# Two-layer cross-attention and expert network: an earlier split of the queries' rows and more weight splitting on GpSimd

## The diff under test

The first layer's output weights (unit 3) go from plain to alone, unit 4 from plain to deep. The last context quarter is split in two halves of 361 columns, and the first keys take the tiles in the order 0, 2, 1, 3. The queries' rows are split ahead of the first four key tiles, and the value weights' split is divided around the queries' low half. The biases are loaded as two single rows ahead of the weights and handled early on ScalarE, one row straight into place. Unit 3's pieces come on GpSimd behind the bias's low half.

```diff
--- before.py
+++ after.py
@@ -119,8 +119,8 @@
 PIECE = UNIT // PIECES
 WAY = {n: "plain" for n in range(NS)}
 WAY.update({n: "pool" for n in [9]})
-WAY.update({n: "deep" for n in [5, 6, 7, 8, 41]})
-WAY.update({n: "alone" for n in [42, 43]})
+WAY.update({n: "deep" for n in [4, 5, 6, 7, 8, 41]})
+WAY.update({n: "alone" for n in [3, 42, 43]})
 POOLED = ("pool", "deep", "alone")
 
 
@@ -275,7 +275,7 @@
         biasF = V[:, EARLY_V0:EARLY_V0 + 3, :, :, :].rearrange("p t h s d -> p (t h s d)").bitcast(fp32)
         biasHi = hc[:, 1, :, :, :].rearrange("p s j t -> p (s j t)")[:, 0:3 * D]
 
-        BIAS_ROWS = 33
+        BIAS_ROWS = (0, 32)
         bias_rows = padB[:, :, :].rearrange("p s n -> p (s n)")
 
         psum = ctx.enter_context(nc.psum_tensor("psum", [P, 8, 512], fp32))
@@ -299,7 +299,7 @@
         ctx_in = [sem(f"ctx_in{c}") for c in range(C)]
         ctx_hi, ctx_lo, ctx_pad = sem("ctx_hi"), sem("ctx_lo"), sem("ctx_pad")
         x_in, small_in, rows_in, bias_in, by_expert_in = sem("x_in"), sem("small_in"), sem("rows_in"), sem("bias_in"), sem("by_expert_in")
-        const_set, bias_hi, bias_lo = sem("const_set"), sem("bias_hi"), sem("bias_lo")
+        const_set, warmed, bias_hi, bias_lo = sem("const_set"), sem("warmed"), sem("bias_hi"), sem("bias_lo")
         pad_set, gates_pad = sem("pad_set"), sem("gates_pad")
         ln_chain = [sem(f"ln_chain{n}") for n in range(4)]
         ln_var = [sem(f"ln_var{n}") for n in range(4)]
@@ -360,6 +360,18 @@
                 return u if u < 4 else J_BANK + u % 2
             return u % 3
 
+        FIRST_KEYS = (0, 2, 1, 3)
+
+        def key_turn(layer, u):
+
+            return FIRST_KEYS.index(u) if layer == 0 and u < 4 else u
+
+        def context_parts(c):
+
+            if c < C - 1:
+                return [slice(0, NK)]
+            return [slice(0, HALF_K), slice(HALF_K, NK)]
+
         def unit_ready(eng, n, k=PIECES - 1):
 
             if WAY[n] == "plain":
@@ -439,10 +451,11 @@
                 if c == 1:
                     sp.dma_start(x[0:TQ, :], a["x"]).then_inc(x_in, 16)
             sp.dma_start(small[:, :], a["small"]).then_inc(small_in, 16)
+            for row in BIAS_ROWS:
+                sp.dma_start(biasF[row:row + 1, :], a["qkv_bias"].partition_broadcast(1)).then_inc(bias_in, 16)
             load(1)
             load(2)
             load(3)
-            sp.dma_start(biasF[0:BIAS_ROWS, :], a["qkv_bias"].partition_broadcast(BIAS_ROWS)).then_inc(bias_in, 16)
             for i in range(12):
                 stack_k(0, i)
             sp.dma_start(rowc[0:TQ, :], a["rows"].partition_broadcast(TQ)).then_inc(rows_in, 16)
@@ -495,7 +508,7 @@
             def bias_low():
 
                 pool.wait_ge(const_set, 1)
-                pool.wait_ge(bias_hi, 2)
+                pool.wait_ge(bias_hi, 3)
 
                 pool.wait_ge(pad_set, 1)
                 nc.gpsimd.tensor_tensor(bias_rows[32:33, :], biasF[32:33, :], biasHi[32:33, :], ALU.subtract).then_inc(bias_lo, 1)
@@ -514,6 +527,7 @@
             pool.wait_ge(q_lo[0], 1)
             pads()
             bias_low()
+            pool_lows(pieces_of(3, 3))
             pool_lows(ATT0_PIECES)
             norm_root(1)
             pool.wait_ge(ffn_used, 2 * NSTEPS)
@@ -542,7 +556,8 @@
             def keep_warm(n, bank):
 
                 for _ in range(n):
-                    mm(psum[:, bank, :], ones[:, :], padB[:, 0, :], start=True, stop=True)
+                    last = mm(psum[:, bank, :], ones[:, :], padB[:, 0, :], start=True, stop=True)
+                return last
 
             def rows_transpose(bank, done):
                 for c in range(C):
@@ -561,7 +576,9 @@
                 for c in range(C):
                     unit_ready(pe, ATT_UNIT[0][0], c)
                     pe.wait_ge(ctx_lo, c + 1)
-                    for u in range(C):
+                    for u in range(C) if c < C - 1 else FIRST_KEYS:
+                        if c == C - 1 and u == 1:
+                            pe.wait_ge(ctx_lo, C + 1)
                         cols = slice(u // 2 * P, (u // 2 + 1) * P)
                         ks = slice(u % 2 * HALF_K, (u % 2 + 1) * HALF_K)
                         ins = three(psum[:, u, 0:HALF_K], [tuple(att_w(0, 0, s, c)[:, cols] for s in range(2))],
@@ -838,7 +855,7 @@
                     ins.then_inc(y1_ps, 1)
 
             pe.wait_ge(const_set, 1)
-            keep_warm(10, J_BANK)
+            keep_warm(10, J_BANK).then_inc(warmed, 1)
             first_keys()
             norm_transpose(0)
             keys(0, 4)
@@ -934,20 +951,17 @@
 
             def bias_high():
 
-                act.wait_ge(bias_in, 16)
-                nc.scalar.activation(biasHi[0:BIAS_ROWS, :], biasF[0:BIAS_ROWS, :], copy, scale=W_SCALE).then_inc(bias_hi, 1)
+                act.wait_ge(bias_in, 32)
+                act.wait_ge(warmed, 1)
+                nc.scalar.activation(biasHi[32:33, :], biasF[32:33, :], copy, scale=W_SCALE).then_inc(bias_hi, 1)
+                nc.scalar.activation(bias_rows[0:1, :], biasF[0:1, :], copy, scale=W_SCALE).then_inc(bias_hi, 1)
 
             def bias_scale():
                 act.wait_ge(bias_hi, 1)
-                nc.scalar.activation(biasF[0:BIAS_ROWS, :], biasF[0:BIAS_ROWS, :], copy, scale=W_SCALE).then_inc(bias_hi, 1)
-
-            def bias_row():
-                act.wait_ge(bias_hi, 1)
-                act.wait_ge(const_set, 1)
-                nc.scalar.activation(bias_rows[0:1, :], biasHi[0:1, :], copy).then_inc(bias_hi, 1)
+                nc.scalar.activation(biasF[32:33, :], biasF[32:33, :], copy, scale=W_SCALE).then_inc(bias_hi, 1)
 
             def keys_high(layer, u):
-                act.wait_ge(k_ps[layer], u + 1)
+                act.wait_ge(k_ps[layer], key_turn(layer, u) + 1)
                 if layer == 1 and u % 4 == 0:
                     act.wait_ge(kst_in[0][u // 4], 16 * 12)
                 ks = slice(u % 2 * HALF_K, (u % 2 + 1) * HALF_K)
@@ -1060,24 +1074,24 @@
             for c in range(C):
                 split([(0, c)])
                 act.wait_ge(ctx_in[c], 16)
-                nc.scalar.activation(ctxH[:, 0, c, 0:NK], ctxF[:, c, :], copy).then_inc(ctx_hi, 1)
+                for ks in context_parts(c):
+                    nc.scalar.activation(ctxH[:, 0, c, ks], ctxF[:, c, ks], copy).then_inc(ctx_hi, 1)
+            bias_high()
             split(pieces_of(1, 1))
-            for u in range(4):
+            norm_high(0)
+            for u in FIRST_KEYS:
                 keys_high(0, u)
-            norm_high(0)
-            split(pieces_of(2, 2))
             keys_high(0, 4)
+            split(pieces_of(2, 2)[:2])
             keys_high(0, 5)
+            split(pieces_of(2, 2)[2:])
             queries_high(0)
-            bias_high()
+            bias_scale()
             keys_high(0, 6)
             stacked_out(0)
-            bias_scale()
             keys_high(0, 7)
-            split(pieces_of(3, 3))
             for t in range(EARLY_V0):
                 vals_high(0, t)
-            bias_row()
             attend(0)
             for u in range(2 * C):
                 keys_high(1, u)
@@ -1194,7 +1208,7 @@
                 low(xT[:, cs, 1, :], half_out(half), 1.0, xT[:, cs, 0, :]).then_inc(ot_lo[layer], 1)
 
             def keys_low(layer, u):
-                dve.wait_ge(k_hi[layer], u + 1)
+                dve.wait_ge(k_hi[layer], key_turn(layer, u) + 1)
                 ks = slice(u % 2 * HALF_K, (u % 2 + 1) * HALF_K)
                 low(KT[:, 1, u // 2, ks], psum[:, key_bank(layer, u), 0:HALF_K], UNSCALE, KT[:, 0, u // 2, ks]).then_inc(k_lo[layer], 1)
 
@@ -1385,25 +1399,26 @@
             dve.wait_ge(const_set, 1)
             for c in range(C):
                 split([(0, c)])
-                dve.wait_ge(ctx_hi, c + 1)
-                v.tensor_tensor(ctxH[:, 1, c, 0:NK], ctxF[:, c, :], ctxH[:, 0, c, 0:NK], ALU.subtract).then_inc(ctx_lo, 1)
+                for k, ks in enumerate(context_parts(c)):
+                    dve.wait_ge(ctx_hi, c + k + 1)
+                    v.tensor_tensor(ctxH[:, 1, c, ks], ctxF[:, c, ks], ctxH[:, 0, c, ks], ALU.subtract).then_inc(ctx_lo, 1)
                 if c == 1:
                     norm_statistics(0, 0)
                 if c == 2:
                     norm_rows(0)
             pick_columns()
             split(pieces_of(1, 1))
-            for u in range(4):
+            norm_low(0)
+            for u in FIRST_KEYS:
                 keys_low(0, u)
-            norm_low(0)
-            split(pieces_of(2, 2))
             keys_low(0, 4)
+            split(pieces_of(2, 2)[:2])
             keys_low(0, 5)
             queries_low(0)
+            split(pieces_of(2, 2)[2:])
             keys_low(0, 6)
             stacked_out(0)
             keys_low(0, 7)
-            split(pieces_of(3, 3))
             for t in range(EARLY_V0):
                 vals_low(0, t)
             attend(0)
```

## What the kernel has to compute

```python
x = x + L0_xattn(layernorm(x), ctx, w_q, w_k, w_v, w_o)        # 16 heads of 32, 722 keys, no bias
x = x + L0_ffn(layernorm(x), gate_w, balance_bias, w1, w2)     # 8 experts of 1024, top 2 by sigmoid score
x = x + L1_xattn(layernorm(x), ctx, ctx, Wq,bq, Wk,bk, Wv,bv, Wo,bo)
x = x + L1_ffn(layernorm(x), Wg, ln_scale, ln_bias, W1,b1, W2,b2)   # 8 experts of 128, top 1, gelu

def xattn(query, ctx):                                         # both layers
    q, k, v = query @ w_q.T, ctx @ w_k.T, ctx @ w_v.T          # heads split off
    attn = softmax(einsum('bqhd,bkhd->bhqk', q, k) / sqrt(32))
    return einsum('bhqk,bkhd->bqhd', attn, v).reshape(B, T_q, 512) @ w_o.T
```

## The kernel as it stood

| | |
|---|---|
| time, median of 3 runs | 273.24 us (272.74 to 274.56) |
| profiled execution, time | 273.43 us |
| its span, slowest core | 271.7 us (the eight cores: 265.6 to 271.7 us) |
| TensorE matmul busy | 229.2 us (84%) |
| VectorE busy | 212.5 us (78%) |
| ScalarE busy | 192.4 us (71%) |
| GpSimd busy | 71.6 us (26%) |
| chain that ended last | TensorE 54%, VectorE 28%, DMA 5%, issue 5%, ScalarE 5% |

### Profiler output for the unedited kernel

One profiled execution on the slowest core, in us unless ns is written; L12 is line 12 of the kernel. 1 busy time (PEld: TensorE's weight loads), 2 busy tenths in 40 slices (PEclk: granted clock), 3 DMA queues, 4 the chain that ended last, 5 costly groups with the idle time before them and its releaser, 6 DMA issues.

```text
span 271.7 us, 7060 instructions; the slowest of 8 cores (265.6 to 271.7 us)
## 1 busy us (share of the span) xinstructions
PE 229.2 (84%) x2936; PEld 171.8 (63%) x2936; DVE 212.5 (78%) x383; ACT 192.4 (71%) x388; POOL 71.6 (26%) x88
## 2 busy tenths in 40 slices
PE   6587999869679799699887798999989798788894
PEld 2255545548467456699887777789946476564582
DVE  4559485887786988989999999894969799965531
ACT  4338866989995655888888878793983799872330
POOL 1100420079999400000000000000039999100000
PEclk9999999995977979999999999999999999999999
DMA  7994599944433599998999999999698000000001
GB/s 170 312 319 150 124 239 232 318 169 168 146 128 111 169 327 276 238 324 286 314 300 333 328 329 320 339 323 326 165 330 221 0 0 2 4 0 2 0 2 30
DMA packets 10214, 53.48 MB, mean 197 GB/s; under 512 B 1649, under 2 KB 1777, under 8 KB 4678
## 3 DMA queue, kind: packets, MB, share of 16 engines
q1 hardware_dynamic: 10182, 53.03, 64.0%
HBM read 48.39 MB, written 0.20 MB: 179 GB/s over the span
## 4 chain that ended last, share of the span: by engine, by line
PE 54%; DVE 28%; DMA 5%; issue 5%; ACT 5%; SPq 2%; POOL 0%; POOLq 0%; ACTq 0%; DVEq 0%
PE psum L538 42%; DVE W L1143 7%; DVE shared L1143 6%; DVE negmax L1226 5%; DMA stage<-in_wq 5%; PE psum L660 5%; DVE KT L1143 2%; PE psum L672 2%; PE psum L648 1%; ACT W L918 1%; PE psum L636 1%; ACT shared L988 1%; DVE bst L1167 1%; SPq L438 1%; DVE xT L1143 1%
## 5 line engine op out<-in xcount | busy, mean ns | idle before, releaser
L918 ACT ACTIVATE W<-stage 128x512 f16<-128x512 f32 x124 | 69.0, 622 | 12.2 <-DMA stage<-in_w 4.5
L1143 DVE SCALAR_TENSOR_TENSOR W<-stage,W 128x512 f16<-128x512 f32 x104 | 70.9, 744 | 7.7 <-ACT W L918 7.7
L487 POOL TENSOR_TENSOR W<-stage,W 128x512 f16<-128x512 f32 x32 | 39.1, 1226 | 2.3
L508 POOL TENSOR_TENSOR rstd<-ve,mhalf 100x1 f32<-100x1 f32 x4 | 2.6, 655 | 136.8 <-DVE ve L1175 119.4
L538 PE MATMUL psum<-ctxH,W 128*128 128x361 f16 x192 | 33.5, 327 | 4.8 <-DVE ctxH L1389 4.3
L538 PE MATMUL psum<-xT,W 128*128 128x100 f16 x720 | 34.9, 207 | 2.7 <-DVE xT L1143 1.8
L660 PE MATMUL psum<-small,shared 100*128 100x100 f32 x192 | 26.8, 282 | 12.0 <-DVE shared L1143 10.0
L538 PEld LDWEIGHTS psum<-xT,W 128*128 128x128 f16 x720 | 33.5, 97 | 3.7 <-issue 3.2
L660 PEld LDWEIGHTS psum<-small,shared 100*128 100x128 f32 x192 | 21.1, 156 | 20.7 <-issue 18.2
L1226 DVE TENSOR_REDUCE negmax<-psum 100x1 f32<-100x722 f32 x32 | 28.8, 902 | 6.8 <-PE psum L648 6.8
L538 PE MATMUL psum<-W,ctxH 128*128 128x512 f16 x144 | 32.9, 379 | 0.5 <-DVE V L1143 0.5
(11 more groups left out here) (137 smaller groups left out, 307.7 us busy)
## 6 DMA issues: line engine op xcount, KB each, us to landing
stage<-in_w SPq DMA_DIRECT2D x36, 1024.0 KB, 8.2
Kst<-KT SPq DMA_DIRECT2D x48, 90.2 KB, 7.3
stage<-in_wq SPq DMA_DIRECT2D x2, 1024.0 KB, 11.1
stage<-in_wv SPq DMA_DIRECT2D x2, 1024.0 KB, 12.1
stage<-in_wo SPq DMA_DIRECT2D x2, 1024.0 KB, 11.9
shared<-in_ctx SPq DMA_DIRECT2D x4, 361.0 KB, 7.7
stage<-in_wk SPq DMA_DIRECT2D x4, 256.0 KB, 6.3
stage<-in_wk SPq DMA_DIRECT2D x1, 1024.0 KB, 13.1
```

Of the source, the lines that this page charges most:

```text
L487: nc.gpsimd.tensor_tensor(out[:, 1, :], src, out[:, 0, :], ALU.subtract).then_inc(lo_pool, 1)
L918: nc.scalar.activation(out[:, 0, :], src, copy, scale=W_SCALE)\
L1143: return v.scalar_tensor_tensor(out, src, scale, high, ALU.mult, ALU.subtract)
```

## Timing with the edit

New time over old: 0.9946, so faster.

The changed kernel takes 272.57 us (median of 21 runs) against 273.85 us for the kernel before in the same rounds (median of 21). The ratio is 0.9946, with a 95% interval of 0.9925 to 0.9967: 1.5 us less, between 0.9 and 2.1. The forecast was 2.7 us less, so the change is real and goes the way that was forecast, at little more than half the size. Ratios and mean spans in this text leave out slow runs (a die at a lower clock, or over 1.5% above the fastest of the kernel), and the profiled execution of the changed kernel is itself among the long ones, so what it alone shows is not laid to the change.

A forecast was written before the change was run, and what follows sets the result against it. The prediction took a chain through ScalarE, VectorE and TensorE to bound the front, GpSimd to pace later stage buffers, and TensorE the experts. Gains of 1.4 + 0.5 + 1.5 - 0.7 = 2.7 us gave 270.5 us, range 267.5 to 273.3.

The forecast's parts named there:

- front: Start of the kernel: queries' low half ahead of four key tiles removes TensorE's 1.76 us wait; 1.4 us at first value product.
- value tiles: First value tile: VectorE loses its 4.22 us split of the output weights, for which TensorE waits about 0.5 us.
- VectorE relieved in attention: Attention: VectorE loses four low halves of unit four, two on the chain with 1.20 us, a third close; about 1.5 us.
- stage buffers late in the tail: Tail of attention: units twelve and thirteen are asked for earlier than they land, which takes 0.7 us off the gain.
- passed on by the expert stage: Experts' stage: bound by TensorE, so it passes on the summed gain of 2.7 us.
- a pacer that the change doesn't speed up: GpSimd reaches unit five at about 54.5 us as before, no sooner, and sets when later stage buffers come free.
- Its added work: GpSimd: some 10 us for the output weights and 1.8 us for each of four pieces, 17.7 us in all.

The follow-up runs named there:

- the front alone: Changed kernel with unit three again split by ScalarE and VectorE, unit four's low halves again on VectorE; 271.82 us against 273.11 us for the kernel before, ratio 0.9972.
- GpSimd's share alone: Kernel before, its front unchanged, with GpSimd splitting the output weights alone and taking unit four's low halves; 273.37 us against 273.11 us, ratio 1.0021.

## Review

### Why the prediction was right in its direction and too large

The forecast was 2.7 us less, as 1.4 (front) + 0.5 (value tiles) + 1.5 (VectorE relieved in attention) - 0.7 (stage buffers late in the tail), all of it passed on by the expert stage. The time fell by 1.5 us (ratio 0.9946, 0.9925 to 0.9967). **The main cause of the gain is the rebuilt front: it brings the expert stage 2.1 us earlier, alone or with the rest. The step that failed is the work taken off VectorE and given to GpSimd (the output weights, and the low halves of unit four), which the forecast had at 0.5 + 1.5 - 0.7 = 1.3 us: it added 0.0 us at the start of the experts, 107.4 us with it and without it.** The front was worth more than its 1.4 us, so the two misses in part cancel, and the direction does not speak for the whole sum.

**The front: right.** With the queries' rows ahead of the first key tiles the queries' product lost its wait of 1.76 us, and the first value product starts 1.6 us earlier over the cores, where 1.4 us was forecast. With the front alone and GpSimd's share undone it is 1.7 us, and the kernel took 271.82 against 273.11 us (ratio 0.9972, 0.9940 to 1.0004; the mean span of the eight cores 1.6 us less, give or take 0.4). No run tells which part of the front did how much of it.

**The value tiles: the size about right, the reason wrong.** From the first value product to the second head the lead grows from 1.6 to 2.3 us; 0.5 us was forecast. The same growth came with the front alone (1.7 to 2.35 us), where VectorE still splits the output weights. So it is not owed to taking that split away, as the forecast had it. That the earlier biases made it (the kernel before has a 1.47 us copy of the bias row on ScalarE behind the early value tiles, and the changed one none) fits the rows, and no run tried it alone. With GpSimd's share alone 0.4 us became 1.1 us, so either does it, and they don't add.

**VectorE relieved in attention: 0.9 us and not 1.5, and it did not last.** 1.5 us was forecast from the low halves of unit four on the chain. Measured between the second and the 15th head: the lead grows by 0.9 us in the changed kernel (2.3 to 3.2) and by none with the front alone (2.35). The growth falls on the sixth and seventh heads (5.6 us for the two before and with the front alone, 4.8 us in the changed kernel). Behind them a head takes 2.5 us in all of these kernels, with ScalarE busy 10.0 of 10 us from 60 to 70 us in each, so VectorE's relief is worth nothing there.

**The tail of attention: a loss was named, its size and its cause were not.** 0.7 us was taken off for weights that land late. Measured, 1.1 us of the lead goes between the 15th head and the experts, and with it all that GpSimd's share had won: with the front alone the lead is 2.35 us at the 15th head and 2.1 us at the experts. Three more traces with the whole change enter the experts at 107.0 to 107.7 us, so this is no chance of one execution. The loads of units twelve and thirteen land 1.9 and 1.4 us earlier than before, and ScalarE waits 0.3 to 1.3 us for a load near 95 us on four of eight cores, but no load stands on the chain of waits there. What takes the 0.9 us is not shown. Two things that lengthen the tail are seen, and neither tells the changed kernel from the front alone. One is the clock: the first key tile of the second layer takes TensorE 2.16 us where the clock is at its full 2.4 GHz, and up to 4.0 us where it is at 1.2 GHz, as it is in stretches of 3 to 14 us between 56 and 98 us in all of these kernels; its median over the cores was 3.5 us in the changed kernel, but 2.5 to 3.1 us in the three other traces of it. The other is VectorE's four splits behind that tile, which run at the same time as GpSimd's last ones. This is VectorE on core 1 of the changed kernel, where GpSimd works up to 89.6 us:

```profile
83.10 5.50 DVE L1157 SCALAR_TENSOR_TENSOR W<-stage,W 128x512 f16<-128x512 f32 x4
...
90.08 2.49 DVE L1157 SCALAR_TENSOR_TENSOR shared<-stage,shared 128x512 f16<-128x512 f32 x4
```

Three of the first four take 1.64 us each, and the later four 0.68 us each. The four take 4.4 us before, 4.9 us in the changed kernel and 4.8 us with the front alone (medians of the cores). GpSimd's last split ends only 1.8 us earlier than before, since it reaches unit five only 0.8 us earlier and works without a pause from there; with the front alone it reaches it 2.3 us earlier and ends 2.1 us earlier. So the forecast had GpSimd rightly as a pacer that the change doesn't speed up, and that this is where the 0.9 us goes is likely, but argued. The Trainium skill says in "Trainium Architecture — The Big Picture", under "What this means for kernel authors", that VectorE and GpSimd contend for a shared port pair, as "an exclusive lock (not a bandwidth split)". The trace agrees that VectorE is slowed beside GpSimd (1.64 against 0.68 us); no run here tells a lock from a split, and none took GpSimd's work away from this place.

**The expert stage is bound by TensorE: incomplete.** It is bound by TensorE's own work plus stalls, in which TensorE waits for its own instructions. They stand, on every core that has them, ahead of the same seven matmuls, 127 or 128 or a multiple of it apart, inside products, where no semaphore is. Summed over a core they are 2.7 us before, 3.8 us with the front alone, 2.5 us with GpSimd's share alone and 5.3 us in the profiled execution of the changed kernel (medians of the cores), and 81.3 us plus these stalls gives the length of the stage within 0.1 us in each: 84.1, 85.1, 83.9 and 86.7 us. With the weight transfers cut to an eighth from unit 14 on the stalls are gone on all cores, and the stage takes 81.3 us in the kernel before and 81.2 us in the changed one. With 64 more matmuls at the start of the kernel the stalls moved 64 matmuls ahead in the program, so they hang on the count of instructions, not on data. And each of the 70 stalls over 0.2 us in the two kernels ends 0.8 to 1.6 us after the landing of the instruction packet for its place. These packets go through the DMA engines, which the weights keep 0.91 to 1.02 busy from 130 to 190 us.

Long stalls can cost clock too. Behind a stall of 1.9 to 3.5 us a stretch of 3.4 us at 1.2 GHz follows four times in the changed kernel (three of its eight cores), once with the front alone and twice with GpSimd's share alone (one core each); other stalls of 1.9 to 2.5 us are followed by none, and the kernel before has none behind a stall.

**Whether the stage passes the lead on: not settled.** With the transfers cut it does: 2.6 us at the start of the stage, 2.4 us at its end, and 2.1 us in the mean span of the cores, give or take 0.4. With full transfers the time shows 1.5 us (0.9 to 2.1) of a lead of 2.1 us, and the front alone 1.6 us in the mean span, give or take 0.4. The missing 0.5 us lies inside these intervals. The profiled execution of the changed kernel, in which the stage takes 2.6 us more and the whole lead is gone, is a long one at 274.7 us; in another execution of the same work, with 64 matmuls more, the stage takes 83.7 us. The kernels that enter the stage early had stalls of 5.8, 3.6 and 3.4 us in the mean of their cores (the whole change, the front alone, and the one with 64 matmuls more), and those that enter late 3.3 and 3.3 us. Without the long execution this is no difference. Also open is whether GpSimd's share adds anything in time: 0.9946 with it and 0.9972 without it overlap, and alone it gives 1.0021 (0.9989 to 1.0052). Its added work was forecast at 17.7 us (some 10 and four times 1.8 are 17.2), and GpSimd was busy 17.0 us more.

### What to carry to other kernels

Taking work from an engine pays only where its wait is the one that ends last, and two reliefs of one wait do not add: measure the lead of each part at the same few events along the kernel, over all cores, before you sum them. A lead is worth what the later stages pass on, so ask of every long stage what TensorE waits for. Here idle time put down to "issue", inside a product and at equal counts of instructions on all cores, was its instruction stream; a wait of 1.9 us at the start of a product, put down to "issue" too, was not. Where the DMA engines are full of weights and TensorE runs thousands of short matmuls, that stream is a cost of its own: with most of the bytes beside it taken away the stage of the kernel before was 2.8 us shorter, and the whole new front is worth 2.1 us at its start. Whether fewer instructions do the same was not tried. And before a stage's length is laid to a change, look whether the profiled execution was a usual one.

### What the hardware showed that was not expected

TensorE's instructions arrive in blocks of 127 to 128 matmuls with their weight loads, a transfer of 16,384 bytes each. When the weight stream held the DMA engines at 0.91 to 1.02, this transfer began 3.5 to 4.2 us (medians) after TensorE had entered the block ahead, single block boundaries cost up to 3.5 us, and all of them 2.5 to 3.8 us over the stage (5.3 us in one long execution). With the weight transfers cut to an eighth, at a share of 0.16, the transfer began at once, and the boundaries cost nothing that the profile shows. The Trainium skill says in "Runtime: NRT & Kernel Launch", under "Instruction fetch mechanics", that instructions come in blocks of 16 KiB, 256 instructions, over a DMA queue of the sequencer, and that crossing a boundary is "mostly hidden". The trace agrees on the block; on the cost the measurement decides: it is hidden only while the DMA engines have room.
